# Expert shares spread over the partitions by DMA, and four late z stores, in a graph and mixture-of-experts kernel

### Which function is being tuned?

```python
x = x + gnn(layernorm(x), edges)          # ends in a batch norm over all rows: z -> z*scale + shift
y = layernorm(x)                          # then the mixture of experts, E = 8, F = 64, K = 2
gate_logits = y @ Wg + bg
weights, selected = top_k(gate_logits, K); weights = softmax(weights)
comb = sum_k weights[k] * one_hot(selected[k], E)         # [rows, 8]: the share of each expert
h = relu(einsum('sbd,edf->sbef', y, W1) + b1)
out = einsum('sbe,sbed->sbd', comb, einsum('sbef,efd->sbed', h, W2) + b2)
out = out + 1/K * (relu(y @ Ws1 + bs1) @ Ws2 + bs2)
x = x + out
```

### Which lines change?

The shares of a group (8 x 512) are copied from the transposes' bank into `comb_T`, stored to a DRAM buffer, and read back by two transfers into `share` (128 x 4 x 512), each row repeated over 64 partitions. The four spread matmuls of a group, their bank and the table `pick_expert` go. The gate and shared chunk of group i+1 is moved into step i ahead of chunk 3, with its work on ScalarE and VectorE, and the logits' transposes come before chunk 0. `weigh(0)` moves behind the third output tile on VectorE, and GpSimd's scaling of z waits for the shares. In the node pass the groups 14 to 17 of its order get z buffers of their own, and are stored after the last load has been issued.

```diff
# combine_nodes
+    LATE = 4
+    z_late = sb("z_late", [P, LATE, GT, D])
+    z_rows = [slots[:, AHEAD + s] for s in range(AHEAD)] + [z_late[:, k] for k in range(LATE)]
+    def is_late(i):
+        return NG - z.HELD - LATE <= i < NG - z.HELD
...
         for i in range(NG):
-            if i < NG - z.HELD:
+            if i < NG - z.HELD and not is_late(i):
                 save(i)
             if i + AHEAD < NG:
                 load_sums(i + AHEAD)
                 load_x(i + AHEAD)
...
+        for i in range(NG - z.HELD - LATE, NG - z.HELD):
+            save(i)
# experts, SyncE
+        def spread_shares(i, s):
+            width = sum(group_tiles(z, i))
+            sp.wait_ge(comb_ready, i + 1)
+            sp.dma_start(shares[s, :, 0:width], comb_T[:, 0:width]).then_inc(share_saved, 16)
+            wait_unless_first(sp, product_ready, HC * i)
+            sp.wait_ge(share_saved, 16 * i + 16)
+            for e in range(2):
+                sp.dma_start(share[e * HALF:(e + 1) * HALF, :, 0:width],
+                             shares[s].rearrange("(c e) n -> e c n", e=2)[e, :, 0:width].partition_broadcast(HALF)
+                             ).then_inc(share_loaded, 16)
...
                 load_z(i + 3, (r + 1) % 2)
+            spread_shares(i, r % 2)
             if not isinstance(i, int) or i > 0:
                 store(i - 1, (r - 1) % 4)
# GpSimd
+            pool.wait_ge(comb_in_ready, i + 1)
             if next_group(z, i, 2):
                 scale(i + 2, s)
# ScalarE; gate_and_shared holds the logits and the shared expert's four operations
             act.wait_ge(comb_transposed, i + 1)
-            nc.scalar.activation(hid_low[0:COMB, s, SH, 0:width], gate_bank[0:COMB, 0:width], ACT.Copy
+            wait_unless_first(act, share_saved, 16 * i)
+            nc.scalar.activation(comb_T[:, 0:width], gate_bank[EXACT:EXACT + NE, 0:width], ACT.Copy
                                  ).then_inc(comb_ready, 1)
+            nc.scalar.activation(hid_low[0:COMB, s, SH, 0:width], gate_bank[0:COMB, 0:width], ACT.Copy)
...
             hidden_high(2)
+            if more:
+                gate_and_shared(i + 1, 1 - s)
+            relu(3)
             if next_group(z, i, 2):
                 layernorm(i + 2, (r + 2) % 4, (0, 1))
-            relu(3)
             hidden_high(3)
# VectorE
             def weigh(c):
                 dve.wait_ge(relu_ready, HC * i + c + 1)
-                dve.wait_ge(weights_spread, HC * i + c + 1)
+                dve.wait_ge(share_loaded, 32 * i + 32)
...
-            weigh(0)
             lows(2)
...
             output(i - 1, (r - 1) % 4, 2)
+            weigh(0)
             lows(3)
...
                 shift(i + 2)
+            if more:
+                shared_rest(i + 1, 1 - s)
             weigh(3)
# TensorE
-            pe.wait_ge(y_low_ready, count_of(i, len(tiles)))
-            hidden(i, s, SH, gate_bank, gate_done)
-            expert_chunk(i, s, 0)
             pe.wait_ge(logits_ready, i + 1)
             pe.wait_ge(shared_ready, i + 1)
             ...   transposes of the logits
+            expert_chunk(i, s, 0)
             transposes(0, 1)
             output(i - 1, 1 - s, 0)
             output(i - 1, 1 - s, 1)
             ...   transposes of the shares
             transposes(2)
             expert_chunk(i, s, 1)
-            spread(i, s, 0)
             output(i - 1, 1 - s, 2)
             transposes(3)
             expert_chunk(i, s, 2)
-            spread(i, s, 1)
             output(i - 1, 1 - s, 3)
-            spread(i, s, 2)
+            if more:
+                gate_and_shared(i + 1, 1 - s)
             expert_chunk(i, s, 3)
-            spread(i, s, 3)
```

More of the change, by code:

```diff
@@ L115, in gnn_moe_kernel @@
     zbuf = nc.dram_tensor("zbuf", [z.NG * z.GN, z.D], F32, kind="Internal").ap()
+    shares = nc.dram_tensor("shares", [2, z.NE, z.GN], F32, kind="Internal").ap()
     with ExitStack() as ctx:
@@ L134, in gnn_moe_kernel @@
         with ExitStack() as scope:
-            experts(nc, scope, z, t, bank, ident, bn2_rows, ring, ew, zbuf, out)
+            experts(nc, scope, z, t, bank, ident, bn2_rows, ring, ew, zbuf, shares, out)
 def scan_and_edges(nc, scope, z, t, bank, ident, node_affine, attn_rows, bn1, bias_rows, ring, gsum):
@@ L1085, in __init__ @@
         self.expert_no = sb("expert_no", [P, z.GT, z.NE])
-        self.pick_expert = sb("pick_expert", [P, z.HC, P], F32R)
 def combine_nodes(nc, scope, z, t, bank, ident, node_affine, attn_rows, bias_rows, bn2_rows, ring, ew, gsum, zbuf):
@@ L1107, in combine_nodes @@
     iota_i = sb("iota_i", [P, GT, NE], I32)
-    pick = [sb(f"pick{k}", [COMB, HC, P]) for k in range(2)]
-    no_weight = sb("no_weight", [P, HC * P])
     g2, b2 = sb("g2", [P, DC]), sb("b2", [P, DC])
@@ L1114, in combine_nodes @@
     x_in = [slots[:, (s + 1) % AHEAD] for s in range(AHEAD)]
-    z_rows = [slots[:, AHEAD + s] for s in range(AHEAD)]
+    z_late = sb("z_late", [P, LATE, GT, D])
+    z_rows = [slots[:, AHEAD + s] for s in range(AHEAD)] + [z_late[:, k] for k in range(LATE)]
     inv_deg = sb("inv_deg", [P, 2, GT])
@@ L1153, in tile_count, with z_slot, last_in_slot, saves_until @@
         return sum(len(tiles_of(k)) for k in range(i)) + min(tiles, len(tiles_of(i)))
+    def is_late(i):
+        return NG - z.HELD - LATE <= i < NG - z.HELD
+    def z_slot(i):
+        return AHEAD + i - (NG - z.HELD - LATE) if is_late(i) else i % AHEAD
+    def last_in_slot(i):
+        return max((k for k in range(i) if z_slot(k) == z_slot(i)), default=None)
+    def saves_until(i, s):
+        return sum(z_slot(k) == s for k in range(min(i, NG - z.HELD)))
+    LATE_SAVES = (NG - 1 + 1) % AHEAD
+    assert all(z_slot(i) != LATE_SAVES for i in range(NG - z.HELD, NG))
     def on_pool(tile):
@@ L1198, in save @@
         def save(i):
-            tiles, s = tiles_of(i), i % AHEAD
+            tiles, s = tiles_of(i), z_slot(i)
             sp.wait_ge(z_ready, tile_count(i, len(tiles)))
@@ L1202, in save @@
             sp.dma_start(zbuf[first:first + len(tiles) * P, :].rearrange("(t p) d -> p t d", p=P),
-                         z_rows[s][:, 0:len(tiles), :]).then_inc(z_saved[s], 16)
+                         z_rows[s][:, 0:len(tiles), :]).then_inc(z_saved[LATE_SAVES if is_late(i) else s], 16)
         def load_experts():
@@ L1249, in _ @@
                 load_vectors()
+        for i in range(NG - z.HELD - LATE, NG - z.HELD):
+            save(i)
         for s in range(AHEAD):
-            sp.wait_ge(z_saved[s], 16 * len(range(s, NG - z.HELD, AHEAD)))
+            sp.wait_ge(z_saved[s], 16 * (saves_until(NG, s) + (LATE if s == LATE_SAVES else 0)))
     @block.gpsimd
@@ L1266, in _ @@
                                 base=-3 * NE, pattern=[[0, 1]], channel_multiplier=1).then_inc(tables, 1)
[L1267 to L1275, removed]
         nc.gpsimd.memset(square_sum[:], 0.0).then_inc(pool_summed, 1)
@@ L1313, in square @@
                 act.wait_ge(pe_summed, squares_until(i - 1, tile + 1, False))
-            nc.scalar.activation(z_square[0:n, tile, :], z_rows[i % AHEAD][0:n, tile, :], ACT.Square
+            nc.scalar.activation(z_square[0:n, tile, :], z_rows[z_slot(i)][0:n, tile, :], ACT.Square
                                  ).then_inc(square_ready, 1)
@@ L1378, in combine @@
             n, s = tiles_of(i)[tile], i % AHEAD
[L1379 to L1383, removed]
+            k, past = z_slot(i), last_in_slot(i)
+            if past is not None:
+                if tile == 0:
+                    dve.wait_ge(z_saved[k], 16 * saves_until(i, k))
+                dve.wait_ge(z_summed, tile_count(past, tile + 1))
+                dve.wait_ge(square_ready, tile_count(past, tile + 1))
             dve.wait_ge(agg_ready, tile_count(i, tile + 1))
             dve.wait_ge(h_ready, tile_count(i, tile + 1))
-            add = nc.vector.scalar_tensor_tensor(z_rows[s][0:n, tile, :], sum_in[0:n, s, tile, 0:D], 0.0,
+            add = nc.vector.scalar_tensor_tensor(z_rows[k][0:n, tile, :], sum_in[0:n, s, tile, 0:D], 0.0,
                                                  h[0:n, tile, :], ALU.max, ALU.add)
@@ L1389, in combine @@
                 o.then(add)
-                add = nc.vector.tensor_tensor(z_rows[s][0:SEQ, tile, :], z_rows[s][0:SEQ, tile, :],
+                add = nc.vector.tensor_tensor(z_rows[k][0:SEQ, tile, :], z_rows[k][0:SEQ, tile, :],
                                               attn_rows[:], ALU.add)
@@ L1400, in split_low @@
                 dve.wait_ge(e_loaded, 16 * LOADS)
-                dve.wait_ge(tables, 4)
+                dve.wait_ge(tables, 3)
                 nc.vector.tensor_scalar(w_out[:, SH, :], w_out[:, SH, :], w_out_scale[:, 0:1], None, ALU.mult
@@ L1417, in split_low @@
             if i == W_OUT + CH + 1:
-                nc.vector.tensor_scalar(ew.pick_expert[:].rearrange("p c m -> p (c m)"), no_weight[:], 0.0, None,
-                                        ALU.mult)
```

(53 more changed lines are left out.)

### Where does the old version spend its time?

How to read it: one execution, slowest core, us unless ns; L and a number is a source line. 1 busy time by engine, 2 the same in 40 slices (tenths; PEclk the granted TensorE clock), 3 DMA queues, 4 the chain that set the end, 5 groups by cost and what they waited for, 6 DMA issues and landing times. The chain is left out here.

```text
span 1365.0 us, 16645 instructions
## 1 busy us (share of the span) xinstructions
PE 1203.4 (88%) x5315; PEld 827.3 (61%) x5315; DVE 906.1 (66%) x2392; ACT 650.4 (48%) x1050; POOL 632.7 (46%) x509
## 2 busy tenths in 40 slices
PE   5978889999999957777773799999999999999998
PEld 0312477777787821111112588888888888888886
DVE  7576677767677535667657777777766777777632
ACT  3464655555556505566541543444444444444441
POOL 5698466767777532233323443333434433333321
PEclk9999999999999979899985899999999999999999
DMA  9989488778887668999831222222233332222111
GB/s 348 368 313 316 154 216 153 148 142 146 149 159 138 87 140 257 344 340 328 285 140 63 92 93 93 94 93 93 93 121 105 129 107 92 92 92 85 55 56 48
DMA packets 116224, 217.25 MB, mean 159 GB/s; under 512 B 14650, under 2 KB 19798, under 8 KB 116145
## 3 DMA queue, kind: packets, MB, share of 16 engines
q1 hardware_dynamic: 98224, 173.72, 36.9%
q0 software_dynamic: 17920, 42.61, 17.1%
HBM read 133.69 MB, written 82.62 MB: 158 GB/s over the span
## 5 line engine op out<-in xcount | busy, mean ns | idle before, releaser
L1684 POOL TENSOR_TENSOR hid_low<-work,hid_high 128x512 fp32r<-128x512 f32 (+1 forms) x80 | 107.8, 1348 | 365.6 <-ACT hid_high L1735 365.6
L468 POOL DMA_INDIRECT gsum<-arena,scatter_at x80 | 128.4, 1605 | 86.1 <-issue 85.8
L1986 PE MATMUL bank<-y_high,w_in_high 128*128 128x512 f32 (+1 forms) x400 | 160.0, 400 | 1.4 <-DVE y_low L1835 1.4
L2027 PE MATMUL bank<-w_out_high,hid_high 128*128 128x512 f32 (+1 forms) x395 | 157.6, 399 | 0.7 <-issue 0.7
L1986 PE MATMUL bank<-y_high,w_in_low 128*128 128x512 f32 (+1 forms) x400 | 156.7, 392 | 0.0
L1986 PE MATMUL bank<-y_low,w_in_high 128*128 128x512 f32 (+1 forms) x400 | 156.6, 391 | 0.0
L1486 PE MATMUL bank<-ring,ones 128*1 128x512 f32 (+1 forms) x158 | 85.9, 629 | 47.6 <-DVE ring L1386 47.6
L1282 POOL TENSOR_TENSOR square_sum<-square_sum,z_square 128x512 f32<-128x512 f32 x39 | 59.8, 1534 | 146.3 <-ACT z_square L1314 146.3
L1008 PE MATMUL bank<-w_high,sum_high 128*128 128x512 f32 x320 | 124.8, 390 | 1.1 <-DVE w_low L826 1.1
L1008 PE MATMUL bank<-w_high,sum_low 128*128 128x512 f32 x320 | 125.3, 392 | 0.0
L1008 PE MATMUL bank<-w_low,sum_high 128*128 128x512 f32 x320 | 125.3, 391 | 0.0
(11 more groups left out here) (269 smaller groups left out, 2773.3 us busy)
## 6 DMA issues: line engine op xcount, KB each, us to landing
ring<-in_x SPq DMA_DIRECT2D x55, 1024.0 KB, 9.7
gsum<-zeros SPq DMA_DIRECT2D x20, 1056.0 KB, 12.9
sum_in<-gsum SPq DMA_DIRECT2D x19, 1056.0 KB, 7.7
out<-ring SPq DMA_DIRECT2D x19, 1024.0 KB, 4.3
zbuf<-ring SPq DMA_DIRECT2D x17, 1024.0 KB, 5.4
ring<-zbuf SPq DMA_DIRECT2D x17, 1024.0 KB, 7.6
dst_row<-in_dst SPq DMA_DIRECT2D x39, 128.0 KB, 4.2
ring<-in_x SPq DMA_DIRECT2D x3, 512.0 KB, 3.4
```

Source lines behind the costliest of these rows:

```text
L468: nc.gpsimd.indirect_dma_start(gsum[:, :], bass.IndirectOffsetOnAxis(ap=scatter_at[:, j % 4, b:b + 1], axis=0), rows_out[:, j % 4, b, :], ...
L1684: nc.gpsimd.tensor_tensor(hid_low[:, s, c, 0:width], product[:, c % 2, 0:width], hid_high[:, s, c, 0:width], ALU.subtract).then_inc(hid_lo ...
L1986: last = nc.tensor.matmul(psum[:, 0:width], w[:, k, c * P:(c + 1) * P], m[:, s, k, 0:width], start=(k == 0 and m is y_high and w is w_in_h ...
L2027: last = nc.tensor.matmul(out_bank[tile % 2][0:n, :], m[:, s, k, at], w[:, k, :], start=(k == SH and m is hid_high), stop=(k == order[-1] ...
```

### How long did it take before?

| what | value |
|---|---|
| median of 3 runs | 1368.1 us |
| profiled execution, its own time | 1366.8 us |
| its span in the trace | 1365.0 us |
| busy: TensorE, VectorE, ScalarE, GpSimd | 1203.4, 906.1, 650.4, 632.7 us |
| node pass, 600 to 661 us: DMA share, rate | 0.97 to 0.99, 314 to 345 GB/s |
| node pass, 661 to 674, 674 to 684, 684 to 693.6 us: DMA share | 0.67, 0.88, 0.96 |
| node pass, 703 to 712 us: DMA share | 0.00 |
| stores of z issued at | ..., 661.92, 674.31, 684.09, 693.66 us |
| expert pass, 860 to 1200 us: TensorE busy, granted clock | 340.00 of 340.00 us, 1.00 |
| the same: VectorE, ScalarE, GpSimd busy; DMA | 241.23, 149.41, 132.12 us; 0.28, 102 GB/s |
| one expert group, from store to store (1020.32 to 1050.88 us) | 30.56 us |

### What happened to the run time?

New time over old: 1.0259, so slower.

The changed kernel took 1404.83 us (1402.22 to 1410.16) beside 1369.55 us (1366.57 to 1371.81) for the kernel before: ratio 1.0259, 95% interval 1.0238 to 1.0281. It is 35 us slower; the forecast was 1356 us, and the range ended at 1371 us.

What follows compares the result with a forecast made beforehand. The prediction took TensorE to bound the expert pass. Its terms, 18.5 us saved, 6 lost to stalls, 2 won in the node pass, less 1 to 2 for contention, gave about 12 us won: 1356 us, range 1346 to 1371.

Steps and rivals of the forecast that it cites:

- the sum: Whole kernel: 18.5 us saved, less 6 stalled, plus 2 in the node pass, less 1 to 2: about 12 us won.
- TensorE bounds the expert pass, and 80 spread matmuls at 0.23 us give 18.5 us: Expert pass: TensorE busy all 340 us, so removing eighty matmuls saves about 18.5 us, 0.93 of each group's 30.56.
- The store of the shares takes 2 us, and the two reads 5 us, so the shares land at T + 8.5: Shares' DRAM round trip: 2 us store, 5 us for a megabyte in two reads, landing 8.5 us after their transposes start.
- From the first product to the logits and the shared expert being ready it takes 10.8 us, and TensorE asks at T + 19.0: Expert group: next logits ready 10.8 us after the first product starts, at T + 19.3; TensorE asks at T + 19.0.
- the stall is 0.3 us a group, 6 us in all: Expert pass: TensorE waits 0.3 us for the next group's logits in 19 groups, costing 6 us.
- The strongest way to the other side: Expert pass: shares 2 us later behind x and z loads, 2.3 us stall a group, about 1392 us; slower had 0.16.
- The first group neither gains nor loses: Expert pass, first group: no outputs cover the shares' round trip, yet no time is gained or lost.
- The late stores win 2 us: Node pass: three stores, about 9 us of transfers, leave the way of the last loads; 2 us won.
- Contention between GpSimd and VectorE costs 1 to 2 us: Whole kernel: GpSimd and VectorE contending takes 1 to 2 us off the gain.

### Why was the prediction wrong?

The main cause: the shares come back from DRAM 10.3 us after their transposes begin, the next group's logits stand behind the third product in ScalarE's order, and so TensorE waits about 2.2 us in nearly every group (37.0 us in 17 waits from 780 us on). In about every second group its clock is lowered for a while behind such a wait. With the logits alone moved ahead of the third product's rounding the kernel took 1345.55 us, ratio 0.9864 to the kernel before, where the change as made has 1.0260; with the shares not waited for at the first products it took 1345.07 us.

The failed step is the time of the two reads of the shares: 5 us in the sum, 7.4 us in the trace. The sum also had no term for the clock.

Point by point; T is the start of the transposes of a group's shares on TensorE, and the times of one group are those with T = 1027.5 us:

- *TensorE bounds the expert pass, and 80 spread matmuls at 0.23 us give 18.5 us.* Right, and shown: in the three kernels without the stall the expert pass took 622.5 to 625.1 us in the traces against 642.2 us before, 17.1 to 19.7 us less, and a group 29.5 us against 30.6. The late products held nothing else on TensorE: with the shares late and only the logits moved, it was busy for all of the 340 us from 860 to 1200 us.
- *The store of the shares takes 2 us, and the two reads 5 us, so the shares land at T + 8.5.* This is the step that failed. The copy ended at T + 1.3 as said, and the store took only 1.47 us. The reads took 7.4 us, from 1030.31 to 1037.7 us, each 6.3 us at the median. The estimate was taken from transfers of another kind: one read of 512 KB of x in 3.4 us, and one store of a megabyte of the output in 4.3 us. These reads fetch each row of 2 KB 64 times. While they ran, the DMA share was 1.01 to 1.06 and the rate 218 to 243 GB/s, where loads of x and z moved 383 GB/s at the same share. Why a repeated row is slower is not shown; that the bytes count is: 128 KB of the same kind landed in 2.9 us and 384 KB in 5.4 us. For the small store, the Trainium skill ("DMA: Bandwidth & Descriptors", Latency and other measured facts) puts the shortest round trip to HBM at about 0.8 us, whatever the size. The 1.47 us lies above that.
- *From the first product to the logits and the shared expert being ready it takes 10.8 us, and TensorE asks at T + 19.0.* Both right: 1037.83 to 1048.55 us is 10.7 us, and TensorE's chunk 3 ended near T + 19.0 (1046.5 us).
- *So the stall is 0.3 us a group, 6 us in all.* Wrong by what the reads took longer. At so small a margin every late microsecond of the shares is a microsecond of stall: 1.8 us later than forecast made 0.3 into 2.1 us, and 0.93 us saved a group was outweighed twice over.
- *The clock was left out.* Without the waits it is 1.00 from 860 to 1200 us; with them, groups with a granted clock of 1.00 took 31.7 us and those with 0.95 took 33.3 us. Against 29.5 us without the stall, the wait costs 2.2 us a group and the clock 1.6 us in about every second group. Over 16 groups the mean is 32.5 us: 2.2 us of wait and 0.8 us of clock. The Trainium skill ("TensorE: Matmul & The Clock Gate", The HAM clock gate) says that the low clock is the engine's resting state and that activity releases it. The trace agrees: it is at 1.2 GHz for part of the 8 us after the wait that ends at 1080.4 us, and back at 2.4 GHz from 1088 us on.
- *The strongest way to the other side: shares 2 us later, behind the loads of x and z, a stall of 2.3 us, 1392 us.* This is what happened, with the right size of stall but not for that reason: the DMA share was 0.01 in the 2 us before the trip, so the loads were over, and in two late groups without such loads the reads took 6.1 and 6.2 us all the same. As for the time, the clock adds some 15 us by an estimate from the groups (0.8 us in 19 of them), and 1404.8 us was measured. It had been given a share of a chance of 0.16, though the margin it hung on was 0.3 us in an estimate of 7 us of transfers that no row showed.
- *The first group neither gains nor loses.* Wrong: the first store of the expert pass was issued 89.2 us after its start against 83.4 us before, 5.8 us later. With the first chunk's shares read first it was 84.5 us, and with only the logits moved 89.7 us, so the late shares cost time there.
- *The late stores win 2 us.* Borne out, though the effect is hardly larger than its doubt: alone on the kernel before they gave a ratio of 0.9983 (0.9970 to 0.9996), 2.2 us. How the two parts add up is not settled: the expert pass alone changed gave 1.0193 on another chip, and the whole 1.0260.
- *Contention between GpSimd and VectorE costs 1 to 2 us.* Not seen in the total. VectorE's four adds of z did stretch, from 2.49 to 3.70 us in one group, but they lie ahead of a product that waited 2.58 us for the shares anyway.
- *All in all about 12 us won.* The terms as given, 18.5 - 6 + 2 less 1 to 2 us, make 12.5 to 13.5 us, and 1.3 + 2 + 5 us put the shares at T + 8.3 and not at T + 8.5. Both differences are too small to matter.

### What carries over to other kernels?

Work taken off the bounding engine is won only while that engine's next demand on the others is still met: put a number on the slack of each such demand, and where it is smaller than the doubt in a transfer's time, take the late case as the likely one. Before giving up on a slow transfer, look at what stands behind it in an engine's fixed order and does not need it; here one block of four operations moved ahead of one rounding turned 2.6% slower into 1.4% faster. If only the first consumer of a read is pressed for time, read its part first.

### What did the hardware show?

- Reads that repeat a row over 64 partitions, issued in pairs, took 6.3 us for 512 KB (median), where a plain 512 KB load took 3.4 us; parts of 384 and 128 KB took 5.4 and 2.9 us. They kept the DMA engines as busy as plain loads do, a share of 1.01 to 1.06, at 218 to 243 GB/s against 383.
- With a wait of 2.1 to 2.4 us per group in a stream of otherwise dense matmuls, TensorE's clock fell in about every second group, so groups of about 31.7 and 33.3 us took turns. Such a wait costs more than its length: 2.2 us became 3.0 us a group on the mean.
- The same unchanged code up to the node pass took from 495.9 to 506.1 us in the eight traces of this study, so that a few microseconds between two single traces say nothing.
